# Macaron layer with sparse experts: low parts of the expert weights spread over more tiles

## The chip, the core and the metric

The kernel runs on one core of a Trainium2 chip, in one launch. The metric is the device time in microseconds. The engines are TensorE (PE in the profile; its weight loads are PEld), VectorE (DVE), ScalarE (ACT), GpSimd (POOL) and SyncE (SP, which here only issues transfers). They run their own queues of instructions and wait for each other on semaphores.

## The reference

The layer takes x of 1024 tokens by 256 and computes

```
x = x + 0.5 * ffn(layernorm(x))
x = x + attention(layernorm(x))        # 16 heads of 16, 4 key groups, window of 128
x = x + 0.5 * ffn(layernorm(x))        # same weights as the first
```

where the feed-forward part is a mixture of experts:

```
scores = sigmoid(x @ router.T)         # 8 experts in 4 groups
best 2 groups, best 2 experts in them, weights normalised, times 2.5
routed = sum over the 2 experts: w_e * (silu(x @ gate_e.T) * (x @ up_e.T)) @ down_e.T   # hidden 176
shared = (silu(x @ sg.T) * (x @ su.T)) @ sd.T                                           # hidden 352
ffn    = routed + shared
```

All is in float32.

## The kernel before

The kernel keeps float32 accuracy on TensorE by splitting each operand in a high part (rounded to a shorter format, on ScalarE) and a low part (the operand less its high part, on VectorE), and by adding three products: high by high, high by low, low by high. `product` (L930 to 938) does this. So weights have to be split as well. For the experts, ScalarE writes the high parts `guh` (gate and up, 128x704 for an expert) and `dnw[..., 0, :]` (down rows, 128x512), and VectorE the low parts `gul` and `dnw[..., 1, :]`. The gate and up weights share their memory with attention and are loaded and split again for the second feed-forward part; the down rows are split only in the first and stay.

The routed part of `ffn(f)` (f = 0 ahead of attention, f = 1 behind it) is sparse. Every token's row is scattered by GpSimd to the region of each of its two experts in DRAM (`xg_dram`), and the experts' rows are then worked off in NS = 23 tiles of 128 rows, s = 0 to 22. A tile goes through all engines:

- SyncE loads its rows into `xg`, a ring of 8 buffers (L431). The load for tile s waits until the products of tile s - 8 were scattered (`s_ys`).
- TensorE transposes the rows (`turn_rows`, L1005); ScalarE writes the high part `th` (`rows_high`, L725); VectorE the low part `tl` (`rows_low`, L1473).
- TensorE multiplies by gate and up (`expert_gate_up`, six matmuls on L937); ScalarE takes `silu` (`gate`, L732); VectorE multiplies (`gated`, L1481 and L1482).
- TensorE transposes the hidden rows (`turn_hidden`, L1030); ScalarE writes `uh` (L739), VectorE `ul` (`hidden_low`, L1488 and L1490).
- TensorE multiplies by the down rows (`expert_down`, five matmuls on L1040); ScalarE copies the result to `y` (L746); GpSimd scatters it to `y_dram` by an indirect DMA (L586), and computes the row numbers `yi` of the tile three later (L580).

TensorE's order in loop step i is: rows of tile i + 2, gate and up of tile i + 1, hidden of tile i, down of tile i - 1. VectorE's order in loop step i is `rows_low(i + 2)`, `gated(i + 1)`, `hidden_low(i)`, and then, in the first steps, the low parts of one more expert. A tile can belong to any expert, but the first tile of expert e is at the earliest tile e, so tile s needs the experts up to s: `expert_gate_up` waits for `s_el` to reach s + 1 while s is below 8. VectorE writes the low parts of experts 0 to READY - 1 = 4 ahead of the loop, between the work of the shared part, and those of experts 5, 6 and 7 in steps 0, 1 and 2. `expert_low` (f = 0, L1456) writes both `gul` and the down rows' low part of an expert and raises `s_el` once, behind the second; `gate_up_low` (f = 1, L1461) writes `gul` alone.

Ahead of tile 0, between tiles 0 and 1, and behind the stage TensorE runs matmuls on zeros (`keep_clock`, L1047) that compute nothing. Behind the first stage there are FILL = 76 of them, a fixed count (74 have a record in the trace), while the products come back from `y_dram` and VectorE adds them into x (`combine`, L1496), normalises (L1294) and hands over to attention.

Of the kernel before, what the change touches and what calls it, by code (L numbers as in the profile page):

```python
# [5 lines left out]
F32 = mybir.dt.float32  # L6
# [4 lines left out]
ALU = mybir.AluOpType  # L11
# [8 lines left out]
E = 8  # L20
# [31 lines left out]
READY = 5  # L52
# [20 lines left out]
def macaron_kernel(nc, x_in, w_blocks, w_small, row_kind, router_bias, out_bias, out):  # L73
    with ExitStack() as ctx:
        def sb(name, shape, dt=F32, stack=ctx):
            return stack.enter_context(nc.sbuf_tensor(name, shape, dt))

        def sem(name):
            return ctx.enter_context(nc.semaphore(name))
# [15 lines left out]
        with ExitStack() as raw_stack:  # L95
            draw = sb("draw", [P, E, 2, 2, H], F32, raw_stack)
        dnw = sb("dnw", [P, E, 2, 2, H], F32R)
# [41 lines left out]
        with ExitStack() as ffn_stack:  # L139
            with ExitStack() as raw_stack:  # L140
                graw = sb("graw", [P, 2 * HC, E * I_MOE], F32, raw_stack)
            gul = sb("gul", [P, 2 * HC, E * I_MOE], F32R, ffn_stack)
            guh = sb("guh", [P, 2 * HC, E * I_MOE], F32R, ffn_stack)
# [96 lines left out]
        s_ew = [sem(f"s_ew{e}") for e in range(E)]  # L240
        s_eh = sem("s_eh")
        s_el = sem("s_el")
        s_g = sem("s_g")
        s_u = sem("s_u")
        s_silu = sem("s_silu")
# [112 lines left out]
        def gate_up_of(w, e):  # L358
            return w[:, :, e * I_MOE:(e + 1) * I_MOE]
# [548 lines left out]
        def _(pe):  # L908
# [124 lines left out]
            def expert_down(f, s, e):  # L1033
                n = NS * f + s
                pe.wait_ge(s_ul, n + 1)
                if s >= 2:
                    pe.wait_ge(s_y, n - 1)
                rows = [v[:, s % 2, c * P:(c + 1) * P] for v, c in ((uh, 0), (uh, 0), (ul, 0), (uh, 1), (uh, 1))]
                for n, (row, c, w) in enumerate(zip(rows, (0, 0, 0, 1, 1), (0, 1, 0, 0, 1))):
                    i = pe.matmul(bank[s % 2][:, 0:H], row, dnw[:, bass.ds(e, 1), c, w, :].rearrange("p a n -> p (a n)"),  # L1040
                                  start=n == 0, stop=n == 4)
                i.then_inc(s_dn, 1)
# [56 lines left out]
            for h in range(2):  # L1099
# [6 lines left out]
                for t in range(TT // 2):  # L1106
                    at = HALF * h + t * P
                    n = 0
                    for c in range(HC):
                        for v in (xh, xl):  # L1110
                            i = pe.matmul(bank[7][:, t * P:(t + 1) * P], v[:, c, at:at + P],
                                          wv[:, c, :, :].rearrange("p a n -> p (a n)"), start=n == 0, stop=n == 2 * HC - 1)
# [139 lines left out]
        def _(dve):  # L1252
# [115 lines left out]
            def route_experts(f, h):  # L1368
                beaten_by(v3(kept[f][h], E), E, thr8, diffs[f][:, 0:HE * E], rank8[f][h])
                dve.tensor_scalar(maskb[:, HT * h:HT * (h + 1), :], v3(rank8[f][h], E), float(TOPK), None, ALU.is_lt).then_inc(s_mask, 1)  # L1370
                dve.wait_ge(s_mask, 2 * f + h + 1)
# [15 lines left out]
            def route_slots(f, h):  # L1387
                dve.wait_ge(s_pos, 2 * f + h + 1)
                ts = slice(HT * h, HT * (h + 1))
                s3 = v3(slot[f][h], E)  # L1390
                link(dve.tensor_tensor(s3, v3(bank[3 - f][:, HE * h:HE * (h + 1)], E), base8[:].unsqueeze(1).to_broadcast([P, HT, E]), ALU.add))
                link(dve.tensor_tensor(s3, s3, maskb[:, ts, :], ALU.mult))
                dve.tensor_reduce(late, s3, AX_X, ALU.max)
                link(dve.tensor_reduce(both, s3, AX_X, ALU.add))
                dve.tensor_copy(idx[:, 1, ts], late)
                dve.tensor_tensor(xa[:, ts, C_S0], both, late, ALU.subtract)
                dve.tensor_tensor(idx[:, 0, ts], both, late, ALU.subtract).then_inc(s_slot, 1)  # L1397

                link(dve.tensor_tensor(s3, s3, late.unsqueeze(2).to_broadcast([P, HT, E]), ALU.is_equal))
# [25 lines left out]
            def shared_hidden(f, k):  # L1425
                dve.wait_ge(s_silu, STEPS * f + k + 1)
                dve.wait_ge(s_u, STEPS * f + k + 1)
                dve.tensor_tensor(act_h[:, k % 2, :], bank[5 + 2 * (k % 2)], act_h[:, k % 2, :], ALU.mult).then_inc(s_h, 1)

            def shared_low(f, k):  # L1430
                dve.wait_ge(s_hh, STEPS * f + k + 1)
                dve.tensor_tensor(hl[:, k, :], act_h[:, k % 2, :], hh[:, k, :].bitcast(F32), ALU.subtract).then_inc(s_hl, 1)
# [15 lines left out]
            def add_shared(f, t):  # L1448
                dve.wait_ge(s_down, 2 * f + t + 1)
                for b in range(2):  # L1450
                    at = 4 * t + 2 * b
                    xs = x[:, at:at + 2, :].rearrange("p t h -> p (t h)")
                    i = dve.scalar_tensor_tensor(out=xs, in0=down_bank(t, b), scalar=0.5, in1=xs, op0=ALU.mult, op1=ALU.add)
                i.then_inc(s_shf, 1)

            def expert_low(e):  # L1456
                dve.wait_ge(s_eh, e + 1)
                dve.tensor_tensor(gate_up_of(gul, e), gate_up_of(graw, e), gate_up_of(guh, e).bitcast(F32), ALU.subtract)
                dve.tensor_tensor(dnw[:, e, :, 1, :], draw[:, e, :, 1, :], dnw[:, e, :, 0, :].bitcast(F32), ALU.subtract).then_inc(s_el, 1)

            def gate_up_low(e):  # L1461
                dve.wait_ge(s_eh, E + e + 1)
                dve.tensor_tensor(gate_up_of(gul, e), gate_up_of(graw, e), gate_up_of(guh, e).bitcast(F32), ALU.subtract).then_inc(s_el, 1)

            def weights_low(f, e):
                if f == 0:
                    expert_low(e)
                else:
                    gate_up_low(e)

            def rows_low(f, s):
                dve.wait_ge(s_th, NS * f + s + 1)
                dve.tensor_tensor(tl[:, s % 2, :], bank[2 + s % 2][:, 0:H], th[:, s % 2, :].bitcast(F32), ALU.subtract).then_inc(s_tl, 1)  # L1473

            def gated(f, s):
                n = NS * f + s
                dve.wait_ge(s_sg, n + 1)
                if s >= 2:
                    dve.wait_ge(s_t2, n - 1)
                up = bank[4 + s % 2][:, I_MOE:EG]  # L1480
                dve.tensor_tensor(hr[:, s % 2, 0:P], up[:, 0:P], sg[:, s % 2, 0:P], ALU.mult)  # L1481
                dve.tensor_tensor(hr[:, s % 2, P:H].rearrange("p (a n) -> p a n", a=2)[:, :, 0:K2],  # L1482
                                  up[:, P:I_MOE].unsqueeze(1).to_broadcast([P, 2, K2]),
                                  sg[:, s % 2, P:I_MOE].unsqueeze(1).to_broadcast([P, 2, K2]), ALU.mult).then_inc(s_m, 1)

            def hidden_low(f, s):
                dve.wait_ge(s_uh, NS * f + s + 1)
                dve.tensor_tensor(ul[:, s % 2, 0:P], bank[6 + s % 2][:, 0:P], uh[:, s % 2, 0:P].bitcast(F32), ALU.subtract)  # L1488
                again = uh[AGAIN:P, s % 2, P:H]
                dve.tensor_tensor(again, bank[6 + s % 2][AGAIN:P, P:H], again.bitcast(F32), ALU.subtract).then_inc(s_ul, 1)  # L1490
# [11 lines left out]
            def ffn(f):  # L1502
                route_experts(f, 1)
                if f == 0:
                    shared_low(f, 0)
                else:
                    shared_hidden(f, 2)
                route_slots(f, 1)
                shared_low(f, 1)
                if f == 0:  # L1510
                    shared_hidden(f, 2)
                shared_hidden(f, 3)
                shared_low(f, 2)
                route_tiles(f)
                shared_low(f, 3)
                shared_hidden(f, 4)
                shared_hidden(f, 5)
                shared_low(f, 4)
                shared_low(f, 5)
                weights_low(f, 0)  # L1520
                add_shared(f, 0)
                dve.memset(hr[:, :, I_MOE:H], 0.0)
                for e in range(1, READY):
                    weights_low(f, e)
                    if e == 2:
                        add_shared(f, 1)
                rows_low(f, 0)
                rows_low(f, 1)
                gated(f, 0)
                for i in range(NS):  # L1530
                    if i + 2 < NS:
                        rows_low(f, i + 2)
                    if i + 1 < NS:
                        gated(f, i + 1)
                    hidden_low(f, i)
                    if READY + i < E:
                        weights_low(f, READY + i)
                route_weights(f, 0)
                route_weights(f, 1)

# [235 lines left out]
```

## Time and profile before

| what | value |
|---|---|
| time, median of 3 runs | 344.03 us (343.91 to 345.38) |
| time of the profiled execution | 347.45 us |
| its span, first to last instruction | 345.7 us |
| TensorE busy | 302.9 us (88%) |
| VectorE busy | 270.7 us (78%) |
| ScalarE busy | 198.1 us (57%) |
| GpSimd busy | 176.8 us (51%) |

The busy shares are means over stages with different limits. What a change in one stage is worth has to be read from that stage: the first expert stage runs from about 51 to 105 us, attention from about 120 to 250, the second expert stage from about 278 to 329. In a timeline each line is one instruction or a few merged ones: start, duration, engine, line, operation, output <- inputs, shapes, and in brackets the idle time of the engine ahead of it and what ended it. Start times count from the start of the span.

### The profile page before, as it was taken

How to read it: one execution, taken by the hardware profiler on the slowest of the kernel's cores; microseconds unless marked ns; L12 is line 12 of the kernel's file. 1: busy time of each engine (PE TensorE's matmuls, PEld its weight loads, DVE VectorE, ACT ScalarE, POOL GpSimd, SP SyncE). 2: the span in 40 equal slices, each digit the busy share in tenths (PEclk: the TensorE clock that was granted, in tenths of full speed). 3: DMA queues.
4: the chain of work that ended last, by engine and by line, in shares of the span. 5: the costliest groups of instructions: out<-in, count | busy, mean ns of one | idle time of the engine just before them, and what ended most of it. 6: DMA issues, size and time to landing. Idle time of an engine off the chain costs nothing.

```text
span 345.7 us, 6969 instructions
## 1 busy us (share of the span) xinstructions
PE 302.9 (88%) x1886; PEld 250.7 (73%) x1891; DVE 270.7 (78%) x740; ACT 198.1 (57%) x606; POOL 176.8 (51%) x251
## 2 busy tenths in 40 slices
PE   7898998899999999797999998599899989999900
PEld 2676977799984567586877886477688879999800
DVE  3888997865667988679898999799878868666646
ACT  2456854567651045779889886774465445566500
POOL 7227733666672053665666465434077317666720
PEclk9898999999999999969999999999999999999975
DMA  6959556243314203443444343730023542423145
GB/s 213 290 146 275 192 163 202 67 125 110 87 69 157 114 2 91 107 94 97 114 114 108 75 99 68 218 119 2 1 92 109 173 126 67 145 86 94 63 179 214
DMA packets 53045, 42.03 MB, mean 122 GB/s; under 512 B 14347, under 2 KB 47887, under 8 KB 52880
## 3 DMA queue, kind: packets, MB, share of 16 engines
q1 hardware_dynamic: 49264, 33.12, 34.2%
q0 software_dynamic: 3744, 8.47, 6.6%
q8 instruction: 17, 0.28, 0.4%
q14 instruction: 20, 0.16, 0.1%
HBM read 21.54 MB, written 13.60 MB: 102 GB/s over the span
## 4 chain that ended last, share of the span: by engine, by line
PE 36%; DVE 25%; DMA 12%; issue 9%; POOL 9%; ACT 6%; SPq 1%; POOLq 0%; DVEq 0%; ACTq 0%
PE psum L937 17%; PE psum L1047 6%; POOL y_dram L586 4%; DMA y_dram<-y,yi 4%; ACT prob L850 4%; POOL xg_dram L568 3%; DVE psum L1589 3%; DMA xg<-xg_dram 3%; DVE nmax L1592 3%; PE psum L1040 2%; DMA yab<-y_dram 2%; PE psum L1168 2%; DVE pall L1634 2%; DMA x<-x_in 2%; POOL yi L580 1%
## 5 line engine op out<-in xcount | busy, mean ns | idle before, releaser
L586 POOL DMA_INDIRECT y_dram<-y,yi x46 | 48.7, 1058 | 37.6 <-ACT y L746 18.2
L644 POOL TENSOR_SCALAR_AFFINE_SELECT pcur<-pall 128x512 fp32r<-128x512 f32 x64 | 42.0, 658 | 39.1 <-ACT pall L867 24.9
L850 ACT ACTIVATE prob<-psum,nmax 128x128 f32<-128x128 f32 x128 | 45.3, 366 | 12.6 <-DVE nmax L1592 12.3
L568 POOL DMA_INDIRECT xg_dram<-xa,idx x32 | 33.5, 1047 | 31.9 <-DVE idx L1397 22.7
L1040 PE MATMUL psum<-dnw,uh 128*128 x184 | 38.7, 303 | 0.7 <-DVE uh L1490 0.7
L1047 PE MATMUL psum<-zeros 128*128 128x512 bf16 x146 | 36.1, 400 | 1.8 <-POOL zeros L522 1.5
L937 PE MATMUL psum<-guh,th 128*128 x92 | 33.6, 366 | 2.9 <-DVE tl L1473 2.9
L732 ACT ACTIVATE sg<-psum 128x176 f32<-128x176 f32 x46 | 14.6, 318 | 29.2 <-PE psum L937 29.2
L937 PE MATMUL psum<-gul,th 128*128 x92 | 29.8, 324 | 0.0
L937 PE MATMUL psum<-guh,tl 128*128 x92 | 29.8, 324 | 0.0
L1040 PEld LDWEIGHTS psum<-dnw,uh 128*128 128x128 f32 x184 | 28.1, 189 | 1.7 <-issue 1.5
L1047 PEld LDWEIGHTS psum<-zeros 128*128 128x128 bf16 x151 | 14.9, 101 | 18.7 <-issue 3.0
L1473 DVE TENSOR_TENSOR tl<-psum,th 128x256 fp32r<-128x256 f32 x46 | 19.4, 423 | 11.4 <-ACT th L725 11.0
L1481 DVE TENSOR_TENSOR hr<-psum,sg 128x128 f32<-128x128 f32 x46 | 13.3, 289 | 18.4 <-ACT sg L732 18.4
L580 POOL TENSOR_SCALAR yi<-xg,rowp 128x1 int32<-128x1 f32 x46 | 20.3, 442 | 14.2 <-DMA xg<-xg_dram 11.9
L1168 PE MATMUL psum<-pall,vprev 128*128 128x512 f32 x64 | 23.6, 451 | 3.8 <-DVE pall L1634 2.2
L850 ACT ACTIVATION_READ_ACCUMULATOR prob<-psum,nmax 128x1 f32 x128 | 26.0, 203 | 0.0
L1589 DVE COPY_PREDICATED psum<-sel_q,psum 128x512 f32<-128x512 int32 x32 | 22.0, 688 | 3.7 <-PE psum L1144 2.4
L746 ACT ACTIVATE y<-psum 128x256 f32<-128x256 f32 x46 | 17.7, 384 | 11.5 <-PE psum L1040 10.8
L725 ACT ACTIVATE th<-psum 128x256 fp32r<-128x256 f32 x46 | 17.5, 380 | 11.5 <-PE psum L1005 11.5
L1592 DVE TENSOR_REDUCE nmax<-psum 128x4 f32<-128x512 f32 x32 | 22.1, 691 | 1.1
L1634 DVE TENSOR_TENSOR pall<-psum,pall 128x512 fp32r<-128x512 f32 x32 | 21.9, 684 | 1.4 <-ACT pall L867 1.2
(255 smaller groups left out, 909.8 us busy)
## 6 DMA issues: line engine op xcount, KB each, us to landing
xg<-xg_dram SPq DMA_DIRECT2D x46, 130.0 KB, 2.2
graw<-w_blocks SPq DMA_DIRECT2D x22, 256.0 KB, 4.5
yab<-y_dram SPq DMA_DIRECT2D x8, 512.0 KB, 5.1
qring<-qs SPq DMA_DIRECT2D x64, 64.0 KB, 2.0
xg_dram<-padrow SPq DMA_DIRECT2D x17, 130.0 KB, 2.7
kring<-keys SPq DMA_DIRECT2D x14, 128.0 KB, 2.3
wsm<-w_small SPq DMA_DIRECT2D x1, 1216.0 KB, 6.9
sraw<-w_blocks SPq DMA_DIRECT2D x3, 384.0 KB, 6.0
```

What stands on the lines that cost most here:

```text
L568: pool.indirect_dma_start(xg_dram, bass.IndirectOffsetOnAxis(ap=idx[:, a, t:t + 1].bitcast(U32), axis=0), xa[:, t, :], None, bounds_check= ...
L580: pool.tensor_scalar(yi[:, s:s + 1], xg[:, s % XG, C_S0:C_S0 + 1], rowp[:, f, s:s + 1], xg[:, s % XG, C_ID:C_ID + 1], ALU.is_equal, ALU.ad ...
L586: pool.indirect_dma_start(y_dram, bass.IndirectOffsetOnAxis(ap=yi[:, s:s + 1].bitcast(U32), axis=0), y[:, s % YR, :], None, bounds_check=T ...
L644: pool.affine_select(out=pcur[:, s, w, :].rearrange("p (h q) -> p h q", h=QG), in_=pall[:, s, w, :].rearrange("p (h q) -> p h q", h=QG), c ...
L850: i = act.activation(prob[:, s, h * P:(h + 1) * P], bank[2 * s + h // 2][:, lo:lo + P], ACT.Exp, bias=nmax[:, s, h:h + 1], accum_out=psums ...
L937: i = pe.matmul(dst, left[a][c], right[b][c], start=first and c == 0 and n == 0, stop=c == chunks - 1 and n == 2, skip_group_check=not first)
L1040: i = pe.matmul(bank[s % 2][:, 0:H], row, dnw[:, bass.ds(e, 1), c, w, :].rearrange("p a n -> p (a n)"), start=n == 0, stop=n == 4)
L1047: pe.matmul(at, zeros[:, 0:P], zeros[:], start=True, stop=True)
L1168: pe.matmul(bank[6], vprev[:, r, cs], pall[:, s, w, :], start=o, stop=False, skip_group_check=True)
L1589: dve.copy_predicated(v[:, :, 0, :], sel_q[:].unsqueeze(1).to_broadcast([P, QG, P]).bitcast(I32), v[:, :, 1, :])\
L1592: dve.tensor_reduce(nmax[:, s, :], v[:, :, 0, :], AX_X, ALU.max, negate=True).then_inc(s_nm, 1)
L1634: dve.tensor_tensor(pall[:, s, 1, :], bank[4 + 3 * s], pall[:, s, 0, :].bitcast(F32), ALU.subtract).then_inc(s_pal, 1)
```

## The change

The low parts of gate and up and those of the down rows become two functions with a semaphore each. `gate_up_low(f, e)` serves both feed-forward parts and raises `s_el`; `down_low(e)` is for f = 0 alone and raises the new semaphore `s_dl`. Ahead of the loop VectorE writes the gate and up low parts of experts 0 to 4, and the down low parts of 0 to 3 only. In the loop, `late_weights(f, i)` does at most one of them in a step: gate and up of experts 5, 6 and 7 in steps 0, 2 and 4; for f = 0 the down rows of experts 4, 5, 6 and 7 in steps 1, 3, 5 and 6. On TensorE `expert_down` waits for `s_dl` to reach s + 1 in the first 8 tiles of f = 0.

```diff
@@ expert_down (TensorE)
                 pe.wait_ge(s_ul, n + 1)
+                if f == 0 and s < E:
+                    pe.wait_ge(s_dl, s + 1)
@@ VectorE
-            def expert_low(e):
+            def gate_up_low(f, e):
+                dve.wait_ge(s_eh, E * f + e + 1)
+                dve.tensor_tensor(gate_up_of(gul, e), gate_up_of(graw, e), gate_up_of(guh, e).bitcast(F32), ALU.subtract).then_inc(s_el, 1)
+
+            def down_low(e):
                 dve.wait_ge(s_eh, e + 1)
-                dve.tensor_tensor(gate_up_of(gul, e), gate_up_of(graw, e), gate_up_of(guh, e).bitcast(F32), ALU.subtract)
-                dve.tensor_tensor(dnw[:, e, :, 1, :], draw[:, e, :, 1, :], dnw[:, e, :, 0, :].bitcast(F32), ALU.subtract).then_inc(s_el, 1)
...
+                dve.tensor_tensor(dnw[:, e, :, 1, :], draw[:, e, :, 1, :], dnw[:, e, :, 0, :].bitcast(F32), ALU.subtract).then_inc(s_dl, 1)
+
+            def late_weights(f, i):
+
+                if i % 2 == 0 and READY + i // 2 < E:
+                    gate_up_low(f, READY + i // 2)
+                elif f == 0 and 0 < i < 6:
+                    down_low(READY - 1 + i // 2)
+                elif f == 0 and i == 6:
+                    down_low(E - 1)
@@ ffn (VectorE)
-                weights_low(f, 0)
+                gate_up_low(f, 0)
+                if f == 0:
+                    down_low(0)
                 add_shared(f, 0)
                 dve.memset(hr[:, :, I_MOE:H], 0.0)
                 for e in range(1, READY):
-                    weights_low(f, e)
+                    gate_up_low(f, e)
+                    if f == 0 and e < READY - 1:
+                        down_low(e)
...
                     hidden_low(f, i)
-                    if READY + i < E:
-                        weights_low(f, READY + i)
+                    late_weights(f, i)
```

## Rows read from the trace of the kernel before

**Rows 1.** The page, part 4: the chain that ended last, by engine.

```profile
PE 36%; DVE 25%; DMA 12%; issue 9%; POOL 9%; ACT 6%; SPq 1%; POOLq 0%; DVEq 0%; ACTq 0%
```

**Rows 2.** Waits, 48 to 106 us: us in total, times, longest us.

```profile
PE psum L937 <- DVE tl L1473: 2.6, 4, 0.9
```

**Rows 3.** Timeline of VectorE, first expert stage, tiles 0 to 3 (start, us).

```profile
51.72 0.68 DVE L1459 TENSOR_TENSOR dnw<-draw,dnw 128x512 fp32r<-128x512 f32 x1
52.32 0.74 DVE L1473 TENSOR_TENSOR tl<-psum,th 128x256 fp32r<-128x256 f32 x2
...
56.68 0.89 DVE L1458 TENSOR_TENSOR gul<-graw,guh 128x704 fp32r<-128x704 f32 x1
57.49 0.69 DVE L1459 TENSOR_TENSOR dnw<-draw,dnw 128x512 fp32r<-128x512 f32 x1
58.20 0.42 DVE L1473 TENSOR_TENSOR tl<-psum,th 128x256 fp32r<-128x256 f32 x1
...
59.52 0.89 DVE L1458 TENSOR_TENSOR gul<-graw,guh 128x704 fp32r<-128x704 f32 x1
```

**Rows 4.** Timeline of TensorE: filler, then first matmul of tiles 0, 3, 5, 7, 9.

```profile
51.80 0.59 PE L1047 MATMUL psum<-zeros 128*128 128x512 bf16 x2
52.87 0.43 PE L937 MATMUL psum<-guh,th 128*128 x1 [0.48 <-DVE tl L1473]
...
58.77 0.42 PE L937 MATMUL psum<-guh,th 128*128 x1 [0.89 <-DVE tl L1473]
...
64.47 0.42 PE L937 MATMUL psum<-guh,th 128*128 x1 [0.60 <-DVE tl L1473]
...
68.58 0.41 PE L937 MATMUL psum<-guh,th 128*128 x1
...
72.58 0.41 PE L937 MATMUL psum<-guh,th 128*128 x1
```

**Rows 5.** Timeline of VectorE, a tile without weight work.

```profile
71.34 0.42 DVE L1473 TENSOR_TENSOR tl<-psum,th 128x256 fp32r<-128x256 f32 x1 [0.20 <-ACT th L725]
```

**Rows 6.** Timeline of VectorE, second expert stage, loop step 0.

```profile
282.87 0.89 DVE L1463 TENSOR_TENSOR gul<-graw,guh 128x704 fp32r<-128x704 f32 x1
283.79 0.42 DVE L1473 TENSOR_TENSOR tl<-psum,th 128x256 fp32r<-128x256 f32 x1
```

**Rows 7.** Timeline of TensorE, second stage: first matmul of tiles 3, 4, 7.

```profile
284.36 0.42 PE L937 MATMUL psum<-guh,th 128*128 x1 [0.30 <-DVE tl L1473]
...
286.63 0.43 PE L937 MATMUL psum<-guh,th 128*128 x1
...
292.88 0.41 PE L937 MATMUL psum<-guh,th 128*128 x1
```

**Rows 8.** Timeline of GpSimd: `yi` and scatters in both expert stages.

```profile
60.05 1.13 POOL L580 TENSOR_SCALAR yi<-xg,rowp 128x1 int32<-128x1 f32 x1
...
75.88 1.05 POOL L586 DMA_INDIRECT y_dram<-y,yi  x1 [0.52 <-POOL yi L580]
...
287.66 1.53 POOL L586 DMA_INDIRECT y_dram<-y,yi  x1 [1.05 <-ACT y L746]
...
289.93 1.06 POOL L586 DMA_INDIRECT y_dram<-y,yi  x1 [0.31 <-issue]
```

**Rows 9.** The chain in order of time, 60 to 110 us: a scatter's landing, a load.

```profile
75.88 5.11 DMA y_dram<-y,yi
...
81.14 2.11 DMA xg<-xg_dram
```

**Rows 10.** Timeline of TensorE: the transposes of tile 15.

```profile
83.30 0.44 PE L1005 MATMUL psum<-ident,xg 128*128 128x128 f32 x2 [0.35 <-DMA xg<-xg_dram]
```

**Rows 11.** Timeline behind the first stage: TensorE's filler, VectorE's normalised rows.

```profile
103.94 16.35 PE L1047 MATMUL psum<-zeros 128*128 128x512 bf16 x74
...
118.08 1.38 DVE L1294 TENSOR_SCALAR xa<-x,mv,rs 128x256 f32<-128x256 f32 x4
```

**Rows 12.** Window 146 to 155: us, busy (x instructions) by engine, PEclk, DMA, GB/s.

```profile
146.00:155.00 9.00, 7.49 (x37) 6.74 (x38) 6.45 (x10) 6.61 (x33) 6.96 (x10) 0.62 0.41 93
```

More of the change, by code:

```diff
@@ L242, in macaron_kernel @@
         s_el = sem("s_el")
+        s_dl = sem("s_dl")
         s_g = sem("s_g")
@@ L1454, in add_shared @@
                 i.then_inc(s_shf, 1)
-            def expert_low(e):
+            def gate_up_low(f, e):
+                dve.wait_ge(s_eh, E * f + e + 1)
+                dve.tensor_tensor(gate_up_of(gul, e), gate_up_of(graw, e), gate_up_of(guh, e).bitcast(F32), ALU.subtract).then_inc(s_el, 1)
+            def down_low(e):
                 dve.wait_ge(s_eh, e + 1)
-                dve.tensor_tensor(gate_up_of(gul, e), gate_up_of(graw, e), gate_up_of(guh, e).bitcast(F32), ALU.subtract)
-                dve.tensor_tensor(dnw[:, e, :, 1, :], draw[:, e, :, 1, :], dnw[:, e, :, 0, :].bitcast(F32), ALU.subtract).then_inc(s_el, 1)
[L1461 to L1469, printed above, removed]
+                dve.tensor_tensor(dnw[:, e, :, 1, :], draw[:, e, :, 1, :], dnw[:, e, :, 0, :].bitcast(F32), ALU.subtract).then_inc(s_dl, 1)
[6 more added lines that the diff above has]
+                    down_low(E - 1)
             def rows_low(f, s):
```

## The prediction, on record before the result

> **What bounds the kernel now.** I read the page first: of the 345.7 us span, the chain of work that ended last is 36% TensorE and 25% VectorE [rows 1]. The change touches only VectorE's order inside the two expert stages, so the question is where VectorE sets the pace there. The waits from 48 to 106 us say it: TensorE waited four times for VectorE's `tl`, 2.6 us in all [rows 2]. VectorE's timeline shows the reason. Before tile 0 can go on, VectorE finishes the down rows' low part of expert 4 (51.72 to 52.32) and only then writes `tl`. In each of the first three tiles it then works without a gap: gate/up low part, down low part, `tl`, the rest, and again the gate/up low part 2.84 us later (56.68 to 59.52) [rows 3]. TensorE follows: it starts the gate and up product of tile 0 at 52.87 after 0.48 us of waiting, that of tile 3 at 58.77 and that of tile 5 at 64.47, so 2.85 us a tile, while tiles 7 to 9 take (72.58 - 68.58) / 2 = 2.00 us each without idle time [rows 4]. So tiles 0 to 2 of the first expert stage are VectorE's, and the rest are TensorE's.
>
> Four durations follow from that. The tile's own work on VectorE, from `tl` to the next weight operation, is 59.52 - 58.20 = 1.32 us. The down low part alone, up to the next `tl`, is 58.20 - 57.49 = 0.71; behind a gate/up part it adds 0.60, as before tile 0. Both together are 58.20 - 56.68 = 1.52 [rows 3]. The gate/up low part alone, with the start of `tl` behind it, is read from the second expert stage, which has only this one: 283.79 - 282.87 = 0.92 [rows 6].
>
> **The change, part by part, first expert stage.** The number of operations stays: 8 gate/up and 8 down low parts. Loop steps 0 to 6 of VectorE now carry: gate/up 5; down 4; gate/up 6; down 5; gate/up 7; down 6; down 7.
>
> (a) Down low part of expert 4 leaves the work ahead of the loop: 0.60 us. `th` of tile 0 is needed by `tl` too, and TensorE's filler matmuls ahead of tile 0 start at 51.80 and are two, of 16.35 / 74 = 0.22 us each, to 52.24 [rows 4, 11]. With `tl` from 51.72 for 0.42 us, and the 0.13 us from its end to TensorE's start, tile 0 can start at 52.27. So all 0.60 count; the filler would eat the rest had it been more. It lies between 0, should `th` come late, and 0.60.
>
> (b) Loop step 0 loses 0.60 us of down work. The tile that waits on it is tile 3: 58.77, less the 0.60 of (a), less these 0.60, is 57.57.
>
> (c) Steps 1 to 6. A step takes what VectorE needs, or TensorE's 2.00 where that is more. With a gate/up part it is 1.32 + 0.92 = 2.24, with a down part 1.32 + 0.71 = 2.03. Tile 3 to tile 9 is then 2.03 + 2.24 + 2.03 + 2.24 + 2.03 + 2.03 = 12.60, and tile 9 starts at 70.17 in place of 72.58 [rows 4]: a gain of 2.41 us, of which the two steps above are 1.20. Bounds: TensorE's 2.00 in every step would give 12.00 and a gain of 3.0; a step for a down part as long as one for gate/up (2.24) would give 13.44 and a gain of 1.6. I take 2.41, since both kinds have a row of their own.
>
> (d) The new wait. TensorE's `expert_down` now also waits for `s_dl`; behind it on that queue are the next tile's transposes and product. By the times above the down low parts of experts 4, 5, 6 and 7 end near 59.0, 63.3, 67.6 and 69.6, and tiles 4 to 7 reach `expert_down` after the product of tiles 6 to 9 begins (63.9, 66.1, 68.1, 70.2, plus about 1.2). The nearest margin is about 1.8 us. `ul` of the same tile, for which the product waits anyway, stands behind the down low part in VectorE's order each time. So the wait costs no stall; eight satisfied waits on an engine queue are the chain's small pieces of about 0.03 us, at most 0.25 us and hidden at least in the VectorE-bound tiles. I take 0. Tiles 0 to 3 need parts that stand ahead of the loop.
>
> (e) What is late next: the gathered rows. Eight buffers hold them, so the load of tile s + 8 waits for the scatter of tile s. Scatter 7 began at 75.88, 3.30 us after the product of tile 9 [rows 4, 8]; it landed after 5.11 us and the load took 2.11, a round of 7.2 us, and TensorE stood idle 0.35 us before the transposes of tile 15 at 83.30 [rows 9, 10]. Those transposes stand just ahead of the product of tile 14. So the room for the round of tile s is product s + 7, less product s + 2, less about 3.4 us: five free tiles leave 6.6. Today the slow tiles give more (s = 1: 70.58 - 58.77 - 3.4 = 8.4); after the change it is 68.13 - 57.57 - 3.4 = 7.2 for s = 1, and 72.17 - 61.83 - 3.4 = 6.9 for s = 3, against 74.58 - 64.47 - 3.4 = 6.7 today. No round gets less room than the free tiles have. A slow round that falls on an early tile now costs what it costs at tile 15, some 0.5 us. Between none more and three more: 0 to 1.5. I take 0: the stall of tile 15 moves along with the scatter that makes it.
>
> (f) Behind the stage. TensorE runs 74 filler matmuls from 103.94 for 16.35 us and then needs the normalised rows, which VectorE has written by 119.46 [rows 11]. Both hang on the end of the expert stage, by a fixed count and by the last scatters, so both move. The attention stage gets the 2.4 us whole. If the transfers behind the stage did not move with it, the rows would still come at 119.46 while the filler ends at 120.29 - 2.4 = 117.9, and 1.6 of the 2.4 us would be lost; that is the limit of this cover.
>
> **Second expert stage.** It splits no down rows; its three gate/up parts move from steps 0, 1, 2 to 0, 2, 4. Step 0 is unchanged (tile 3 at 284.36); the step from tile 3 to 4 took 2.27, and tile 7 began at 292.88 [rows 7]. Now steps 1 and 3 carry nothing: 2.00. In a free tile VectorE idles 0.20 before `tl`, which begins at 71.34 and ends at 71.76 for a product at 72.58 [rows 4, 5]. An extra 0.92 there starts `tl` 0.75 later, at 72.09, to end at 72.51; with the 0.13 to TensorE that is 0.06 late. So tile 7 begins at 284.36 + 2.00 + 2.07 + 2.00 + 2.07 = 292.50, 0.38 earlier. Bounds 0 (stalls on loads absorb it) and 0.5 (both fully hidden). I take 0.4.
>
> **Sum.** 2.4 + 0.4 = 2.8 us. The profiled execution took 347.45 us around its 345.7 us span, so it would take 344.65. Its excess over the 344.03 us median is 3.4 us; in the window from 146 to 155 us, in attention, the granted clock is 0.62, so TensorE was for a part of it at the lower of its two levels (1.2 GHz), which is worth 9 x 0.38 = 3.4 us where TensorE sets the pace [rows 12]. Against the median: 344.03 - 2.8 = **341.2 us**.
>
> [...] While VectorE splits weights, GpSimd is held: `yi` took 1.13 us at 60.05, and the scatter issue at 287.66 took 1.53 against 1.06 at 75.88 [rows 8]. [...]
>
> **The rivals.** *GpSimd falls behind.* A scatter starts 3.30 us after its second next tile's product (75.88 - 72.58), which is 1.1 to 1.3 us into the following tile, just where the spread low parts now run (from about 0.75, for 0.7 to 0.9). Scatters 0 to 5 are each held, by 0.47 as the row shows; at most by 0.9. GpSimd's round of scatter, `yi` and gaps was 289.93 - 287.66 = 2.27 us with the hold [rows 8], against tiles of 12.60 / 6 = 2.10. The lag adds up to 6 x 0.17 = 1.0 us; it leaves a round 6.9 - 1.0 = 5.9 us of room, and one of 7.2 us then stalls TensorE for 1.3. For: the rows. Against: the stretched `yi` of today go, and a lagging scatter leaves the overlap. It gives back 1.3: 342.5 us.
>
> *TensorE's clock falls once more.* Place: the start of attention. The fall in the window from 146 to 155 us is priced above at 3.4 us, what the profiled execution has over the median. Everything before it is now 2.4 us earlier against the chip's own course. If the typical execution catches one such stretch it takes 344.6, no change; if two, 348.0, and that is slower. It decides from two on. For: one was caught in the profile; against: attention's work is the same.
>
> *It does not do what it says*: TensorE's queue is bound by something else in tiles 0 to 5 and the time stays 344.0. Against: the idle time ends at `tl` each time.
>
> *More than said*: the slow landing of scatter 7 and the like fall away with the new rhythm, two or three stalls of 0.5 less: 339.8 us.
>
> **How the numbers follow.** Forecast 0.60; GpSimd behind 0.17; one clock stretch more 0.08; two 0.05; nothing 0.03; more than said 0.07. A measurement tells 0.5%, 1.7 us, from no change: faster means under 342.3. Faster is forecast, more than said, and a third of the GpSimd case (a milder hold): 0.73. Slower is the two clock stretches, 0.05. The same is the rest, 0.22. The forecast's own range, with (c) and the second stage at their ends, is 340.5 to 342.4. The range takes in (c) and (e) at their ends and the GpSimd case in full: 339.6 to 343.6.
>
> **What would show it.** Right: `tl` of tile 0 near 51.7; products of tiles 0, 3, 5, 9 at 52.3, 57.6, 61.8, 70.2; VectorE without gaps until tile 8; no TensorE wait that ends at a down low part (`dnw` on L1459's successor); the filler starts 2.4 us earlier; in the second stage tile 7 about 8.1 us behind tile 3. Wrong: scatter issues of 1.3 to 1.5 us in tiles 0 to 5 with later loads and TensorE idle at tiles 8 to 13; or the same early gain and a later start of attention that didn't move.

## The result and the profile after

The changed kernel took 341.79 us (median of 20 runs, 340.28 to 346.78), the kernel before 344.22 (20 runs, 341.49 to 347.31). The ratio is 0.993, 95% interval 0.9909 to 0.9951: 2.4 us less. Two more measurements of the same kernel, made beside the experiments, gave 0.9961 (0.9931 to 0.9991) and 0.9935 (0.9897 to 0.9973). Weighted by their intervals the three make 0.994, give or take 0.0016, so 2.1 us (1.5 to 2.6). The forecast was 341.2 and 2.8 us. The profile of the kernel before is of a slow execution (347.45 us); its expert stages are still those of its ordinary executions, since e2 and e3 below, which keep its first stage, repeat tile 0 to 3 within 0.03 us and tile 3 to 9 within 0.1.

A run of this kernel scatters by some 2 us. The steps of a stage repeat within a few hundredths, as long as no load of rows comes late. So everything below is read from stages: the distance between two instructions that stand on both sides of the step in question.

The profiled execution of the changed kernel took 341.18 us, its span is 339.4. The first view is VectorE's timeline in the first expert stage, as in [rows 3]; columns are start and duration.

```profile
47.55 0.68 DVE L1465 TENSOR_TENSOR dnw<-draw,dnw 128x512 fp32r<-128x512 f32 x1
48.15 0.88 DVE L1461 TENSOR_TENSOR gul<-graw,guh 128x704 fp32r<-128x704 f32 x1
49.06 0.42 DVE L1478 TENSOR_TENSOR tl<-psum,th 128x256 fp32r<-128x256 f32 x1
...
53.44 0.89 DVE L1461 TENSOR_TENSOR gul<-graw,guh 128x704 fp32r<-128x704 f32 x1
54.37 0.42 DVE L1478 TENSOR_TENSOR tl<-psum,th 128x256 fp32r<-128x256 f32 x1
...
55.69 0.72 DVE L1465 TENSOR_TENSOR dnw<-draw,dnw 128x512 fp32r<-128x512 f32 x1
56.44 0.42 DVE L1478 TENSOR_TENSOR tl<-psum,th 128x256 fp32r<-128x256 f32 x1
...
57.76 0.89 DVE L1461 TENSOR_TENSOR gul<-graw,guh 128x704 fp32r<-128x704 f32 x1
58.68 0.42 DVE L1478 TENSOR_TENSOR tl<-psum,th 128x256 fp32r<-128x256 f32 x1
```

The chain that ended last has kept TensorE's share, and VectorE's fell from 25% to 24% [rows 1]. The larger shift from DMA (12% to 7%) to GpSimd (9% to 14%) was not followed up; a few microseconds of 340 can't be read from shares:

```profile
PE 36%; DVE 24%; POOL 14%; issue 11%; DMA 7%; ACT 6%; SPq 0%; POOLq 0%; DVEq 0%; ACTq 0%
```

In VectorE's timeline there is one weight operation between two `tl` now, and `tl` of tile 0 stands behind a gate/up part, no longer behind a down part. From `tl` to `tl` it is 2.07 us over a down part and 2.24 over a gate/up part, where a step with both took 2.84 in [rows 3]. The first two lines below are the last matmul of the shared part and the transposes of tile 0. TensorE's first matmuls of tiles 0, 3, 4, 5, 7 and 9 answer to [rows 4], and the last two lines, tiles 3 and 7 of the second stage, to [rows 7]:

```profile
45.22 0.29 PE L938 MATMUL psum<-shh,hl 128*128 128x256 f32 x1
...
48.17 0.44 PE L1006 MATMUL psum<-ident,xg 128*128 128x128 f32 x2
...
49.62 0.44 PE L938 MATMUL psum<-guh,th 128*128 x1
...
54.93 0.43 PE L938 MATMUL psum<-guh,th 128*128 x1 [0.30 <-DVE tl L1478]
...
57.00 0.42 PE L938 MATMUL psum<-guh,th 128*128 x1
...
59.25 0.43 PE L938 MATMUL psum<-guh,th 128*128 x1
...
63.53 0.42 PE L938 MATMUL psum<-guh,th 128*128 x1
...
67.62 0.42 PE L938 MATMUL psum<-guh,th 128*128 x1
...
279.56 0.42 PE L938 MATMUL psum<-guh,th 128*128 x1 [0.30 <-DVE tl L1478]
...
287.74 0.42 PE L938 MATMUL psum<-guh,th 128*128 x1
```

The absolute times must not be compared with [rows 4]: the whole stage began 2.8 us earlier for a reason that lies ahead of it. The last product of the shared part starts at 45.22 here and at 47.98 before, and the change touches nothing on TensorE ahead of that. From 0 to 40 us TensorE's granted clock was 1.00 here and 0.91 before. The distances can be compared. Tile 0 to tile 3 takes 54.93 - 49.62 = 5.31 us (before 5.90), tile 3 to tile 9 67.62 - 54.93 = 12.69 (before 13.81), tile 3 to tile 7 of the second stage 8.18 (before 8.52). TensorE's waits for `tl` in the first stage have shrunk from 2.6 us in four [rows 2] to this, in the view of waits from 45 to 103 us:

```profile
PE psum L938 <- DVE tl L1478: 0.3, 1, 0.3
```

The gaps that remain in steps 1 to 6 are too short to be printed as idle; they show only as tiles of 2.04 to 2.25 in place of 2.00.

### The profile page after: what moved, and what is told of

The parts are those of the page before. It is cut to its first block, busy times and chain, and to the rows that moved or that the text cites. A ratio compares the mean times of both kernels' runs of the same rounds, so it can differ in the third digit from the quotient of the medians.

```text
span 339.4 us, 6976 instructions
## 1 busy us (share of the span) xinstructions
PE 302.1 (89%) x1891; PEld 251.2 (74%) x1891; DVE 271.1 (80%) x740; ACT 198.1 (58%) x606; POOL 175.5 (52%) x251
## 4 chain that ended last, share of the span: by engine, by line
PE 36%; DVE 24%; POOL 14%; issue 11%; DMA 7%; ACT 6%; SPq 0%; POOLq 0%; DVEq 0%; ACTq 0%
PE psum L938 12%; POOL y_dram L587 6%; PE psum L1050 5%; POOL xg_dram L569 5%; ACT prob L851 4%; PE psum L1043 4%; DVE psum L1597 3%; DVE nmax L1600 3%; PE psum L1171 2%; DVE x L1501 2%; DMA xg_dram<-xa,idx 2%; POOL yi L581 2%; PE psum L1179 2%; PE psum L1006 2%; DVE pall L1642 2%
## 5 line engine op out<-in xcount | busy, mean ns | idle before, releaser
L587 POOL DMA_INDIRECT y_dram<-y,yi x46 | 49.5, 1077 | 34.7 <-POOL yi L581 18.0
L851 ACT ACTIVATE prob<-psum,nmax 128x128 f32<-128x128 f32 x128 | 45.3, 366 | 12.6 <-DVE nmax L1600 12.4
L1171 PE MATMUL psum<-pall,vprev 128*128 128x512 f32 x64 | 24.3, 461 | 3.8 <-DVE pall L1642 2.2
L581 POOL TENSOR_SCALAR yi<-xg,rowp 128x1 int32<-128x1 f32 x46 | 17.9, 390 | 13.0 <-DMA xg<-xg_dram 10.7
L1157 PE MATMUL psum<-ident,prob 128*128 128x128 f32 x128 | 20.6, 287 | 2.7 <-DVE xl L1315 2.7
```

The lines of the kernel that those rows point to most:

```text
L581: pool.tensor_scalar(yi[:, s:s + 1], xg[:, s % XG, C_S0:C_S0 + 1], rowp[:, f, s:s + 1], xg[:, s % XG, C_ID:C_ID + 1], ALU.is_equal, ALU.ad ...
L587: pool.indirect_dma_start(y_dram, bass.IndirectOffsetOnAxis(ap=yi[:, s:s + 1].bitcast(U32), axis=0), y[:, s % YR, :], None, bounds_check=T ...
L851: i = act.activation(prob[:, s, h * P:(h + 1) * P], bank[2 * s + h // 2][:, lo:lo + P], ACT.Exp, bias=nmax[:, s, h:h + 1], accum_out=psums ...
L1157: i = pe.transpose(bank[4 + 3 * s][:, at:at + P], prob[:, s, at:at + P], ident[:])
L1171: pe.matmul(bank[6], vprev[:, r, cs], pall[:, s, w, :], start=o, stop=False, skip_group_check=True)
```

## The experiments

Every experiment is read by the same four distances. "Entry" is from the last matmul of the shared part to the product of tile 0, as 49.62 - 45.22 above. Times in us, from each kernel's profile:

| kernel | entry | tile 0 to 3 | tile 3 to 9 | second stage, tile 3 to 7 |
|---|---|---|---|---|
| before | 4.89 | 5.90 | 13.81 | 8.52 |
| changed | 4.40 | 5.31 | 12.69 | 8.18 |
| changed, second time | 4.29 | 5.27 | 12.72 | 8.19 |
| e1, first stage only | 4.29 | 5.29 | 12.68 | 8.53 |
| e2, second stage only | 4.89 | 5.87 | 13.80 | 8.17 |
| e3, waits only | 4.89 | 5.87 | 13.71 | 8.51 |
| e4, down part of expert 4 back ahead | 4.89 | 5.27 | 12.46 | 8.18 |
| e5, late down parts on GpSimd | 4.53 | 5.38 | 12.20 | 8.19 |
| e6, late down parts twice | 4.62 | 5.30 | 15.13 | 8.19 |
| e7, pairs in steps 0, 2, 4 | 4.91 | 5.88 | 13.39 | 8.19 |
| e8, 72 fillers | 4.29 | 5.30 | 12.72 | 8.19 |
| e9, GpSimd, steps 1, 3, 4 | 4.30 | 4.75 | 12.34 | 8.33 |
| changed, third time | 4.68 | 5.33 | 12.71 | 8.21 |
| e11, kernel of e9 again | 4.64 | 4.78 | 12.34 | 8.32 |

**The first stage alone, and the second alone.** In the first kernel `late_weights` keeps the old steps for f = 1; in the second only these are moved, and the first stage is that of the kernel before.

```diff
+                if f == 1:
+                    if READY + i < E:
+                        gate_up_low(f, READY + i)
-                if i % 2 == 0 and READY + i // 2 < E:
+                elif i % 2 == 0 and READY + i // 2 < E:
```

> The spread and the split only in the first expert stage; the second keeps the three gate/up low parts in steps 0, 1, 2. If VectorE's step sum is the cause: product of tile 0 about 1.45 us after its transposes (2.16 before), tile 0 to 3 in 5.3 us, tile 3 to 9 in 12.7 us; second stage, tile 3 to 7, 8.5 us as before. Time 2.4 us under the kernel before, so ratio about 0.993. If the second stage carried the gain or the gain came from luck with loads: ratio 0.997 or more. If GpSimd's held scatters cost something, tiles 8 to 13 show TensorE idle <-DMA xg.

> The kernel before with only the second stage's gate/up low parts moved to steps 0, 2, 4. Step sum: first stage as before (tile 0 to 3 in 5.9, tile 3 to 9 in 13.8 us); second stage, tile 3 to 7, in 8.15 us in place of 8.52. Time 0.4 us less, ratio 0.999, not told from 1. Rival (free steps do not absorb a low part, each costs 0.25): tile 3 to 7 stays 8.5.

Measured: 0.9955 (0.9914 to 0.9995) and 1.0027 (0.9992 to 1.0062). The last three distances came out as expected for both kernels, within 0.03 us. The entry fell by 0.60 in the first and not in the second, though the product of tile 0 came 1.56 us behind its transposes where 1.45 were expected. The whole times are less sharp: by its ratio the first is 1.5 us less where 2.4 were expected, inside its interval (its median, 343.28, is only 0.6 under the 343.88 beside it); the second is 0.9 us more where 0.4 less were expected, and its interval includes no change but not quite the ratio of 0.999. So the second stage's 0.35 us is shown by the stage and not by the time.

**The wait alone.** Semaphores and waits of the change, low parts in the old places.

```diff
+                if READY + i < E:
+                    gate_up_low(f, READY + i)
+                    if f == 0:
+                        down_low(READY + i)
```

> The changed kernel with its two semaphores and its extra wait on TensorE, but all low parts back in the old places and order. If the new wait and the second signal cost nothing: tile 0 to 3 in 5.9 us, tile 3 to 9 in 13.8 us, tile 0 product 2.1 to 2.2 us after its transposes; a tile without weight work 2.00. If eight satisfied waits cost what small queue pieces cost, up to 0.25 us more over tiles 0 to 8.

Measured: 342.58 us in one run. The entry (4.89) and tile 0 to 3 (5.87) are those of the kernel before, tile 3 to 9 is 13.71 against 13.81, and tiles without weight work take 2.00. The product of tile 0 came 1.80 us behind its transposes where 2.1 to 2.2 were expected: the transposes were 0.36 us later than in the kernel before, against the last product of the shared part, and the entry stayed. The eight waits on `s_dl` cost nothing that can be seen.

**The entry.** The down low part of expert 4 goes back ahead of the loop; step 1 is free.

```diff
-                    if f == 0 and e < READY - 1:
+                    if f == 0:
                         down_low(e)
...
-                elif f == 0 and 0 < i < 6:
+                elif f == 0 and 1 < i < 6:
```

> The changed kernel with the down low part of expert 4 back ahead of the loop, so step 1 is free. Step sum: unless the tile's rows come late, product of tile 0 some 0.6 us later behind its transposes than in the changed kernel (2.1 against 1.45), tile 0 to 3 5.3 us, tile 3 to 9 in 12.6 to 12.7 (step 1 costs 2.00 in place of 2.07). Rival: the entry of the stage is set by the scatter and load of tile 0's rows, not by VectorE; then the product of tile 0 is still 1.45 us behind the transposes.

Measured: 343.16 us in one run. TensorE's timeline, last matmul of the shared part and first of tile 0:

```profile
45.49 0.29 PE L938 MATMUL psum<-shh,hl 128*128 128x256 f32 x1
...
50.38 0.42 PE L938 MATMUL psum<-guh,th 128*128 x1 [0.28 <-DVE tl L1478]
```

and the same two of the changed kernel in its second profile:

```profile
46.08 0.29 PE L938 MATMUL psum<-shh,hl 128*128 128x256 f32 x1
...
50.37 0.42 PE L938 MATMUL psum<-guh,th 128*128 x1
```

4.89 against 4.29: the operation ahead of the loop costs its whole 0.60 us, and without it the wait for `tl` is gone. The rival that the load sets the entry is right in part. In the first profile of the changed kernel the transposes of tile 0 came only at 48.17, when the scatter and the load of its rows had landed, and the entry is 4.40. In its third profile they waited 0.33 us for the load, VectorE's `tl` then waited 0.30 us for `th`, and the entry is 4.68. Over all profiles, the kernels with that operation ahead of the loop have entries of 4.89 to 4.91, and those without it 4.29 to 4.68; they do not overlap. In the loop, tile 3 to 9 came out at 12.46, under the 12.6 to 12.7 expected: the free step saves 0.06 itself, and the gate/up part behind it now costs 0.07 (2.07 between the products) where it cost 0.25 behind a down part. I had not counted the second.

**The late down parts twice.** Four more subtractions of the same shape, into a spare buffer.

```diff
                 elif f == 0 and 0 < i < 6:
+                    down_again(READY - 1 + i // 2)
                     down_low(READY - 1 + i // 2)
```

> The changed kernel, with each down low part that stands in the loop computed once more into a spare buffer ahead of its own write: four more 128x512 subtractions, in steps 1, 3, 5 and 6. If VectorE sets the pace of every one of these steps: each takes 2.64 in place of 2.04, tile 3 to 9 takes 12.69 + 4 x 0.60 = 15.1 us. If TensorE set it (as its back-to-back rows suggest) and VectorE had slack: about 13.5 us or less.

Measured: 345.54 us in one run, tile 3 to 9 in 15.13 us where 15.1 were expected. VectorE's timeline in step 1, and TensorE's waits:

```profile
56.00 0.73 DVE L1469 TENSOR_TENSOR act_h<-draw,dnw 128x512 f32<-128x512 f32 x1
56.66 0.68 DVE L1465 TENSOR_TENSOR dnw<-draw,dnw 128x512 fp32r<-128x512 f32 x1
57.37 0.42 DVE L1484 TENSOR_TENSOR tl<-psum,th 128x256 fp32r<-128x256 f32 x1
```

```profile
57.94 0.43 PE L938 MATMUL psum<-guh,th 128*128 x1 [0.43 <-DVE tl L1484]
...
62.84 0.43 PE L938 MATMUL psum<-guh,th 128*128 x1 [0.39 <-DVE tl L1484]
```

(15.13 - 12.69) / 4 = 0.61 us for each, the full length of the operation. So VectorE sets the pace of steps 1, 3, 5 and 6 in the changed kernel too, though TensorE shows no idle time there. Steps 2 and 4 were not doubled; they take 2.25 and 2.24 us, VectorE's sum of 1.32 + 0.92.

**Spread, but not split.** Both parts of an expert in one step, with free steps between; the down part of expert 4 is ahead of the loop again.

```diff
                 if i % 2 == 0 and READY + i // 2 < E:
                     gate_up_low(f, READY + i // 2)
+                    if f == 0:
+                        down_low(READY + i // 2)
```

> Both low parts of an expert stay together, but the pairs stand in steps 0, 2 and 4, with free steps between; the down part of expert 4 is ahead of the loop as before. Step sum with a free step that absorbs: tile 0 to 3 5.9 us; steps 1 to 6 of 2.01, 2.67, 2.04, 2.67, 2.01, 2.01, so tile 3 to 9 in 13.4 us: worse than the changed kernel's 12.69 by 0.7, better than 13.81 by 0.4. If free steps absorb nothing: 13.81 as before.

Measured: 344.25 us in one run, tile 0 to 3 in 5.88 and tile 3 to 9 in 13.39, with steps of 2.01, 2.68, 2.01, 2.68, 2.01 and 2.00. VectorE around one pair:

```profile
59.99 0.89 DVE L1461 TENSOR_TENSOR gul<-graw,guh 128x704 fp32r<-128x704 f32 x1
60.80 0.68 DVE L1465 TENSOR_TENSOR dnw<-draw,dnw 128x512 fp32r<-128x512 f32 x1
61.52 0.42 DVE L1476 TENSOR_TENSOR tl<-psum,th 128x256 fp32r<-128x256 f32 x1
```

A pair behind a free step costs 0.67 where a pair behind a pair cost 0.84 [rows 3]. So of the 1.12 us between tiles 3 and 9, the spread alone is worth 0.42 and the split 0.70; the split also frees 0.6 in step 0.

**What carries the gain to attention.** `FILL = 76` becomes 72.

> The changed kernel with 72 filler matmuls behind the first expert stage in place of 76. If the fixed filler is what carries the shift to attention: from the last down product to the first transposes of attention 16.42 - 4 x 0.216 = 15.55 us, and the rows, ready about 0.96 us before the filler's end, still don't hold it up (they would by 0.1 at most). If the transfers and VectorE set it, the transposes stay 16.4 us behind the last down product and show idle <-DVE xa.

Measured: 343.45 us in one run. TensorE: last down product, first transposes and first product of attention, in the kernel before,

```profile
103.48 0.39 PE L1040 MATMUL psum<-dnw,uh 128*128 x2
...
120.13 1.04 PE L917 MATMUL psum<-ident,xa 128*128 128x128 f32 x8
...
122.83 0.47 PE L937 MATMUL psum<-xh,ah 128*128 128x512 f32 x1
```

in the changed kernel,

```profile
97.83 0.40 PE L1043 MATMUL psum<-dnw,uh 128*128 x2
...
114.49 1.04 PE L918 MATMUL psum<-ident,xa 128*128 128x128 f32 x8
...
117.19 0.47 PE L938 MATMUL psum<-xh,ah 128*128 128x512 f32 x1
```

and with 72 fillers:

```profile
98.66 0.39 PE L1043 MATMUL psum<-dnw,uh 128*128 x2
...
114.44 1.04 PE L918 MATMUL psum<-ident,xa 128*128 128x128 f32 x8
...
117.84 0.47 PE L938 MATMUL psum<-xh,ah 128*128 128x512 f32 x1 [0.64 <-DVE xl L1322]
```

Down product to transposes: 16.65, 16.66 and 15.78 us, so the shift passes whole and four fillers are 0.88 us. The expected 15.55 started from 16.42 in place of 16.66. But the first product of attention follows after 19.35, 19.36 and 19.18: of the 0.88 only 0.18 are left, which the expectation, with its 0.1 at most for the transposes alone, had not looked at. The reason is that VectorE's `xl` now stands behind a `combine` that began at 114.58 and took 1.79. The filler has little slack to give.

**The late down parts on GpSimd.** VectorE's loop keeps only the gate/up parts.

```diff
 pool, ffn(f), behind the first three product_rows
+                if f == 0:
+                    for e in range(READY - 1, E):
+                        pool.wait_ge(s_eh, e + 1)
+                        pool.tensor_tensor(dnw[:, e, :, 1, :], draw[:, e, :, 1, :],
+                            dnw[:, e, :, 0, :].bitcast(F32), ALU.subtract).then_inc(s_dp, 1)
```

> The changed kernel, but the down low parts of experts 4 to 7 are written by GpSimd, between its first three yi and scatter 0, where it stood idle 5.7 us; VectorE's loop keeps only the three gate/up parts in steps 0, 2, 4. If VectorE's step sum holds: tile 3 to 9 in about 12.2 us (2.01, 2.07, 2.04, 2.07, 2.01, 2.01) against 12.69, and 13.81 before. GpSimd's four subtractions take 1.3 to 1.6 us each, 5.2 to 6.4 together, so scatter 0 is up to 1 us late, inside the room of its round. Rival (the two engines hold each other): VectorE's gate/up part of step 0 waits for a GpSimd subtraction, tile 0 to 3 takes up to 6.5 us in place of 5.3, and the kernel is no faster than the changed one. Time: ratio to the kernel before 0.991 by the step sum, 0.994 to 0.996 by the rival.

Measured: 0.9911 (0.9878 to 0.9944), tile 3 to 9 in 12.20 us as expected. GpSimd:

```profile
50.57 5.66 POOL L600 TENSOR_TENSOR dnw<-draw,dnw 128x512 fp32r<-128x512 f32 x4
56.39 1.08 POOL L588 DMA_INDIRECT y_dram<-y,yi  x1 [0.16 <-issue]
```

The last of the four, from 54.3 on, took 1.92 us against 1.29 of the others, while VectorE's gate/up part ran beside it (54.14 to 55.10, 0.96 us against 0.89); tile 0 to 3 took 0.07 longer than in the changed kernel. The rival priced that at over a microsecond and is out.

**A better place for the gate/up parts.** The distances between products show what a gate/up part costs by its place. With one in step 0, product 3 comes 2.68 us after product 2; behind a free step a part costs 0.07, behind another part 0.24. So on top of e5 the three stand in steps 1, 3 and 4.

```diff
-                if i % 2 == 0 and READY + i // 2 < E:
-                    gate_up_low(f, READY + i // 2)
+                if i in (1, 3, 4):
+                    gate_up_low(f, READY + (1, 3, 4).index(i))
```

> The kernel in which GpSimd writes the late down low parts, and in which VectorE's three gate/up parts stand in steps 1, 3 and 4 of the loop in place of 0, 2 and 4, in both stages. A part in step 0 lengthened the wait from product 2 to product 3 to 2.68 us; a part behind a free step cost 0.07, one behind another part 0.24. If that is how the steps add up: products 2 to 3 take 2.0, tile 0 to 3 4.65 us in place of 5.3, tile 3 to 9 12.4 in place of 12.2, so about 0.45 us less in each stage and some 0.9 in all against the kernel with GpSimd, 1.7 against the changed one. Ratio to the kernel before 0.988. Rival: the first tiles are bound by the length of their own chain over the engines (fill of the pipeline), and products 2 to 3 still take about 2.6; then nothing is gained.

> The changed kernel itself, beside the other on the same chip. Steps as before: tile 0 to 3 5.3 us, tile 3 to 9 12.7 us, second stage tile 3 to 7 8.18 us. Ratio 0.993 by the earlier measurement; by the sum of its stages 2.4 to 2.8 us, 0.992 to 0.993.

Measured in that call: 340.92 us, ratio 0.9911 (0.9876 to 0.9946), and 342.91 us, 0.9961 (0.9931 to 0.9991), for the changed kernel. First matmuls of tiles 1, 2 and 3:

```profile
51.60 0.41 PE L943 MATMUL psum<-guh,th 128*128 x1
...
53.02 0.41 PE L943 MATMUL psum<-guh,th 128*128 x1
...
55.15 0.41 PE L943 MATMUL psum<-guh,th 128*128 x1
```

Product 3 comes 2.13 us behind product 2; 2.0 were expected, so of the rival that the first tiles are bound by their own chain 0.13 us holds. Products 3 to 7 follow after 2.00, 1.99, 2.09 and 2.25: the part in step 1 costs nothing that can be seen. Tiles 0 to 9 take 17.09 us against 18.00 of the changed kernel, and tiles 0 to 7 of the second stage 13.11 against 13.49. Of the whole times, 0.988 and 0.992 to 0.993 were expected. The first lies in its interval; the changed kernel's 0.9961 missed, though all its steps came as expected; its executions had a mean granted clock of 0.956 there and those of the kernel before 0.959, which is 1 us of clock. A second measurement of both:

> The kernel of steps 1, 3 and 4 with GpSimd's down low parts a second time. By its stages it saves 0.6 ahead of tile 0, 2.6 over tiles 0 to 9 and 0.75 in the second stage, 3.9 us against the kernel before: ratio 0.9885. If something behind the stages takes part of it back, 0.991 as measured the first time.

> The changed kernel a third time, beside it. Its stages save 0.60 + 1.71 + 0.34 = 2.65 us: ratio 0.9923. Two measurements gave 0.993 and 0.996. If the stages' sum passes whole, this one lies at 0.992 to 0.993 and the ratio to the other kernel of this call is 1.004; if attention takes part of it back, 0.995 or more.

Measured: 342.77 us, 0.9894 (0.985 to 0.9938), and 343.75 us, 0.9935 (0.9897 to 0.9973). Between the two kernels of this call that is a ratio of 1.0041, as expected, but both intervals are wide, and the second holds 0.992 as well as 0.995: whether attention takes part back this call doesn't decide. By its steps the changed kernel saved 2.2 us here and not 2.65, as its entry was 4.68, and the other one 3.4 and not 3.9, with an entry of 4.64 and 13.23 for tiles 0 to 7 of the second stage. The two ratios of the kernel with GpSimd and steps 1, 3, 4 make 0.990, about 3.3 us less than before and less than the changed kernel. Against e5 (0.9911) the whole times show no difference; that it is faster than e5, by 0.49 us over tiles 0 to 9 and 0.39 in the second stage, only the stages show.

## Why the prediction was right

The forecast, 341.2 us inside 339.6 to 343.6, held. By its own steps:

- (a) The down part ahead of the loop, 0.60 expected, less "should `th` come late": the entry fell from 4.89 to 4.29 in e1, e8 and the second profile of the changed kernel, to 4.40 in its first and 4.68 in its third. So the term is 0.21 to 0.60 us, 0.43 in the mean of the three. `th` did come late, because the load of tile 0's rows landed late. The row of the two filler matmuls reads 0.59 us, to 52.39, and not 0.44; by it tile 0 could not have started before 52.39, and yet the 0.60 were there, so this end did not bind.
- (b) Step 0, 0.60 expected: tile 0 to 3 fell by 0.59, 0.63 and 0.57 in the three profiles.
- (c) Steps 1 to 6 as 2.03 and 2.24, 12.60 together: 2.07, 2.25, 2.04, 2.24, 2.05 and 2.04 us between the products, 12.69. The gain from this term is 1.12 instead of 1.21. e6 shows for the steps with a down part that they are VectorE's, as the sum assumed.
- (d) The wait, 0 expected: 0 in e3.
- (e) The loads, 0 expected. TensorE did not wait for a load between tiles 8 and 13 in the first profile. Single waits of 0.30 to 0.46 us, somewhere between products 12 and 20, stand in five of the eleven profiles with the new order in the first stage, and in one of three with the old ([rows 10], 0.35). The second stage has such waits too, of 0.32 to 0.83 us between products 10 and 11, in one of three profiles with its old order and in four of eleven with the new. These are too few to show a relation to the order of VectorE's work, or to exclude one; what makes a landing slow was not tried.
- (f) Passed whole: 16.65 and 16.66 us from the last down product to attention.
- Second stage, 0.38 expected: 0.34, with steps of 2.01, 2.08, 2.02 and 2.07 us. The working has a slip: 0.92 less the idle 0.20 is 0.72, not the 0.75 by which it delays `tl`.

With the entry at its best the stages add up to 0.60 + 0.59 + 1.12 + 0.34 = 2.65 us, and the forecast had 2.8. Profile by profile they make 2.54, 2.65 and 2.19, 2.5 in the mean, which lies inside the interval of the measured 2.1 (1.5 to 2.6). So the steps were right to 0.1 us, and half of the forecast's small excess lies in (a), which was taken at its upper bound.

Is something given back between the stages? From the last down product of the first stage to the first transposes of the second it was 174.12 us before and 174.96, 173.36 and 176.75 in the three profiles of the changed kernel (272.79 - 97.83 is the first of them). Over all fourteen profiles the distance follows the granted clock. Clock lost is here the length of a window times what the granted clock lacks to 1, summed over windows of 1 us of that distance:

| clock lost, us | first stage in the old order | in a new order |
|---|---|---|
| 3.4 | 174.12 (before), 174.22 (e3) | 173.36 (changed, second), 173.02 (e5), 173.80 (e9) |
| 5.1 | | 174.60 (e4) |
| 6.8 | 175.54 (e2) | 174.96 (changed, first), 175.72 (e1), 174.95 (e7), 175.68 (e8) |
| 8.5 | | 176.75 (changed, third), 175.69 (e6), 177.12 (e11) |

At the same clock the distance is not longer in the new order, so nothing is seen to be given back. The 5.1 us of clock between the first and the last row cost 2.8 us of time in the mean, so a microsecond of lost clock costs about 0.55 here.

The rivals. *GpSimd falls behind* fails, though its premise, that scatters are held, is right. GpSimd's scatters 1 to 4 of the changed kernel:

```profile
58.25 1.32 POOL L587 DMA_INDIRECT y_dram<-y,yi  x1 [1.05 <-ACT y L747]
...
60.30 1.33 POOL L587 DMA_INDIRECT y_dram<-y,yi  x1 [0.30 <-issue]
...
62.54 1.32 POOL L587 DMA_INDIRECT y_dram<-y,yi  x1 [0.48 <-POOL yi L581]
...
64.58 1.34 POOL L587 DMA_INDIRECT y_dram<-y,yi  x1 [0.29 <-issue]
```

Each is held some 0.27 us over the free 1.06, as they start inside a weight operation that has 0.4 us left; the row from which the prediction took 0.47 started with 0.61 left. With 0.27 GpSimd's round fits in a tile (they start 2.04 to 2.24 us apart, as the products do), and no lag builds up. *The clock falls once more* read its row wrongly. The stretch of [rows 12] is not what the profiled execution had over the median: all fourteen profiles have one there (in e4 half as long), at 0.50, which is the lower level (1.2 GHz). It begins in or just behind the same wait of TensorE for ScalarE. Before and changed:

```profile
147.20 0.22 PE L1141 MATMUL psum<-negs 128*128 128x128 bf16 x1 [1.64 <-ACT prob L850]
...
141.78 0.27 PE L1144 MATMUL psum<-negs 128*128 128x128 bf16 x1 [1.64 <-ACT prob L851]
```

It moved with the program, and from 140 to 158 us the granted clock is 0.81 in the kernel before and in all three profiles of the changed one. The profiled execution before had two short stretches more ahead of 30 us (0.91 from 0 to 40), which fits with its shared part ending 2.8 us later. Two further stretches, between 219 and 242 us, come in some executions: in the first and third profiles of the changed kernel as in e2, and not in its second, in e3 or in the kernel before. The mean granted clock of all executions was 0.956 to 0.959 in four measurements of the kernel before and the same in three of the changed one. So the change costs no clock that can be seen.

*It does not do what it says* is excluded by e1 and e4. *More than said* is not borne out: waits for loads still come in some profiles, and the time is 2.1 us less, not 4.2.

## What to carry to other kernels

Cost an engine's step as the sum of its own instructions and compare it with the other engine's step. TensorE printed no idle time here and was still held up by VectorE, by 0.04 to 0.25 us a step; doubling the suspected operation shows such a thing at once. In this kernel one-off work in the pipelined loop was cheapest as one piece a step with a free step ahead of it, and dear in step 0: the same subtraction cost 0.55 us there (2.68 against 2.13), nothing that can be seen in step 1, 0.07 behind a free step and 0.24 behind another part. And when stages agree to hundredths while whole runs scatter by 2 us, settle a change of 2 us by the stages.

## What the runs showed that was not expected

A scatter issue on GpSimd that starts while VectorE subtracts two SBUF operands is held until that operation is nearly over. It ends 0.92 to 0.95 us behind VectorE's end: with 0.4 us left it takes 1.31 to 1.35 us against the free 1.06, with 0.61 left 1.53, and in e3, with 0.76 left, 1.71. A VectorE operation that starts behind the scatter issue doesn't hold it (1.04 to 1.08). GpSimd does the 128x512 subtraction in 1.29 us against VectorE's 0.69. In the one place where it ran beside VectorE's, that cost GpSimd 0.63 us and VectorE 0.07.
